# Second pieces' weights copied by ScalarE, and a separate order for the last steps of a transformer block kernel

### What is the reference?

```python
mod = (silu(c) @ wmod).reshape(8, 6, 1, 128)
sa, ca, ga, sb, cb, gb = (mod[:, n] for n in range(6))
ga, gb = (sign(g) * maximum(abs(g), 0.25) for g in (ga, gb))   # sign(0) is 1
h = layernorm(x) * (1 + ca) + sa
x = x + ga * attention(h, w_q, w_k, w_v)      # causal, rope, 16 interleaved "heads" only in the projections
h = layernorm(x) * (1 + cb) + sb              # [4096, 128] as rows
logits = h @ gate_w                           # [4096, 32]
ids, score = argmax(logits), sigmoid(max(logits))
shared = (silu(h @ sg_w) * (h @ su_w)) @ sd_w             # 128 -> 256 -> 128
routed = for each row: (silu(s @ rg_w[id]) * (s @ ru_w[id])) @ rd_w[id], s = h * score
x = x + gb * (shared + routed)
```

### Which lines change?

ScalarE copies the second pieces' weights from the experts' weights that are in SBUF already, to the same six spare buffers; SyncE's loads of them are gone. The steps after the last block's attention have their own order on each engine: the shared expert's products use four banks in place of two, the last three blocks' down weights are multiplied by the gate first (on GpSimd), so the product is added without a gating pass, the last block uses Silu in place of Tanh and two VectorE operations, and the last two blocks' down products, additions and scatters go by halves. The number and place of matmuls without use ahead of and after the tables differ. Closed tail rows are blanked at 64-row places of their own behind the sorted rows, which takes two more sort steps.

```diff
-SPARES_FROM = 12
+SPARES_FROM, SPARES_EACH, SPARES_AHEAD = 9, 3, 3
...
+AWAKE_BEFORE_TABLE, AWAKE_AFTER_TABLE = 6, 2
 
...
+FIRST_STEP = -2
+LAST = NB - 1
+HALVED = LAST - 1
+GATED = LAST - 2
...
+    made = [(kind, k) for b in range(FIRST_STEP, NB) for kind, k in step(b) if 0 <= k < NB]
+    return {use: n for n, use in enumerate(made + list(drain))}
...
-    ("n2", b - 1)])
+    ("n2", b - 1)], [("p2", LAST), ("p3", LAST), ("h2", LAST - 1), ("n2", LAST), ("h2", LAST)])
...
-SORT_STEPS = 3 + (E.bit_length() - 1) + 17
+DRAIN_USES = [
+    ("down", LAST - 2), ("s0", LAST - 1), ("s1", LAST - 1), ("s2", LAST - 1), ("s3", LAST - 1), ("down0", LAST - 1),
+    ("s0", LAST), ("down1", LAST - 1), ("s1", LAST), ("s2", LAST), ("s3", LAST), ("down0", LAST), ("down1", LAST)]
+DRAIN_BANKS = [0, 1, 2, 3]
...
 def product_of(kind, b):
 
-    return use_of(kind, b, Q_USES)
+    if (kind, b.k) in Q_USES:
+        return use_of(kind, b, Q_USES)
+    n = DRAIN_USES.index((kind, b.k))
+    bank = DRAIN_BANKS[n % len(DRAIN_BANKS)]
+    return bank, products_in(bank, n)
+def products_in(bank, drained=len(DRAIN_USES)):
+    in_drain = sum(DRAIN_BANKS[n % len(DRAIN_BANKS)] == bank for n in range(drained))
+    return (uses_of_bank(Q_USES, bank) if bank < 2 else 0) + in_drain
...
+        gated_sd = carver(qkt[:, 0].rearrange("p a t -> p (a t)"))(LAST + 1 - GATED, FC * D)
+        last_act_t = carver(qkt[:, 1].rearrange("p a t -> p (a t)"))(2, FC * T // 2)
...
+        q_full = [sem(f"q_full{n}") for n in range(4)]
+        q_out = [sem(f"q_out{n}") for n in range(4)]
...
         BT = bank[0:2]
-        BQ = bank[2:4]
...
-                    if k >= E + SPARES:
-                        load_spare(k, k + 1)
...
-            def load_spare(first, end):
...
-                    for n, w in enumerate((rg_w, ru_w)):
-                        of = w.rearrange("e p (h n) -> (e p h) n", h=FC)[bass.ds(expert, FC * D)]
-                        sp.dma_start(spare[:, n * F:(n + 1) * F].rearrange("p (h n) -> p h n", h=FC),
-                                     of.rearrange("(p h) n -> p h n", h=FC)).then_inc(landed_in, 16)
-                    of = rd_w.rearrange("e f n -> (e f) n")[bass.ds(expert, FC * D)]
-                    sp.dma_start(spare[:, 2 * F:].rearrange("p (c n) -> p c n", c=FC),
-                                 of.rearrange("(c p) n -> p c n", p=P)).then_inc(landed_in, 16)
...
-                if e >= SPARES_FROM and (e - SPARES_FROM) % 3 == 0 and (e - SPARES_FROM) // 3 < SPARES:
-                    k = E + (e - SPARES_FROM) // 3
-                    load_spare(k, k + 1)
...
                     pool.wait_ge(pos_done, b.k + 1)
-                    bk, before = product_of("down", b)
+                if j == 0 or (j == 2 and b.k >= HALVED):
+                    bk, before = product_of(down_uses(b, j), b)
...
+            def drain():
+                last = At(LAST)
+                pool.wait_ge(s_full, TILES * LAST)
+                for n in range(LAST + 1 - GATED):
+                    nc.gpsimd.tensor_tensor(gated_sd[:, n].rearrange("p (c n) -> p c n", c=FC), w_sd[:, :, :],
+                                            tok[:, GATED + n, 0:1, C_GATE:C_GATE + D].broadcast_to([P, FC, D]), ALU.mult
+                                            ).then_inc(sd_gated, 1)
+                for j in range(TILES):
+                    scatter(last + -3, j)
+                rstd_of(last, 1)
+                for b in range(GATED, NB):
+                    for j in range(TILES):
+                        scatter(At(b), j)
 
             pool.wait_ge(ids_made, 1)
             batches(step)
+            drain()
 
...
                 if before:
                     pe.wait_ge(q_out[bk], before)
+                elif bk >= 2:
+                    pe.wait_ge(exp_done, NB * TILES)
...
+                if b.k >= GATED:
+                    pe.wait_ge(sd_gated, b.k - GATED + 1)
+                for j in range(first, end):
                     for ch in range(FC):
-                        last = nc.tensor.matmul(to[:, j * D:(j + 1) * D],
-                                                sh_act_t[:, j // 2, ch, (j % 2) * P:(j % 2 + 1) * P], w_sd[:, ch],
+                        half = last_act_t[:, j // 2].rearrange("p (c t) -> p c t", c=FC) if b.k == LAST else sh_act_t[:, j // 2]
+                        w = gated_sd[:, b.k - GATED, ch * D:(ch + 1) * D] if b.k >= GATED else w_sd[:, ch]
+                        last = nc.tensor.matmul(to[:, j * D:(j + 1) * D], half[:, ch, (j % 2) * P:(j % 2 + 1) * P], w,
                                                 start=(ch == 0), stop=(ch == FC - 1))
                 last.then_inc(full, 1)
 
+            def half_down(b, half):
+                for ch in range(FC):
+                    bk, before = product_of(f"s{half * FC + ch}", b)
+                    pe.wait_ge(q_out[bk], before + 1)
+                to, full = product_bank(f"down{half}", b)
+                down_of(to, b, half * TILES // 2, (half + 1) * TILES // 2, full)
             def stay_awake(n):
 
-                pe.wait_ge(exp_done, NB * TILES)
+                pe.wait_ge(x2_done, NB)
                 for _ in range(n):
-                    nc.tensor.matmul(BS[0][:, :], ident, cosines, start=True, stop=True)
+                    nc.tensor.matmul(BY[:, :], ident, cosines, start=True, stop=True)
 
             def table_rows():
...
-                if b.k == NB + 2:
-                    stay_awake(AWAKE_BEFORE_LAST)
...
+            def drain():
+                last = At(LAST)
+                values(last, 1)
+                probs_turned(last, 2)
+                route(last + -1)
+                probs_turned(last, 3)
+                values(last, 2)
+                values(last, 3)
+                rank(last + -1)
+                shared_down(last + -2)
+                shared_up(last + -1, 0)
+                rows_again(last + -1)
+                shared_up(last + -1, 1)
+                shared_up(last + -1, 2)
+                second_t(last)
+                shared_up(last + -1, 3)
+                route(last)
+                half_down(last + -1, 0)
+                rows_again(last)
+                shared_up(last, 0)
+                rank(last)
+                half_down(last + -1, 1)
+                shared_up(last, 1)
+                shared_up(last, 2)
+                shared_up(last, 3)
+                half_down(last, 0)
+                half_down(last, 1)
...
-            stay_awake(AWAKE_AFTER_LAST)
+            drain()
+            stay_awake(AWAKE_BEFORE_TABLE)
             table_rows()
+            stay_awake(AWAKE_AFTER_TABLE)
...
-                    pe.wait_ge(spare_in[overflow(b) % SPARES], 48 * (overflow(b) // SPARES + 1))
+                    pe.wait_ge(spare_made, 2 * (overflow(b) + 1))
...
+                if b.k == LAST:
+                    nc.scalar.activation(sh_silu[:, n % 2], BQ[bk][:, 0:T // 2], ACT.Silu).then_inc(tanh_done, 1)
+                    return
...
                 for n in range(1, NB // 2):
                     gates_out(n)
...
+                last = At(LAST)
+                scaled_out(last + -2)
+                exponentials(last, 2)
+                probs_out(last, 1)
+                shared_tanh(last + -2, 2)
+                second_out(last + -1)
+                exponentials(last, 3)
+                shared_tanh(last + -2, 3)
+                probs_out(last, 2)
+                probs_out(last, 3)
+                shared_tanh(last + -1, 0)
+                sigmoid_exp(last + -1)
+                shared_tanh(last + -1, 1)
+                scaled_out(last + -1)
+                shared_tanh(last + -1, 2)
+                second_out(last)
+                shared_tanh(last + -1, 3)
+                sigmoid_exp(last)
+                scaled_out(last)
+                for n in range(2 * FC):
+                    shared_tanh(last, n)
...
+            def second_experts(first, end):
+                if first == 0:
+                    act.wait_ge(expert_done, EXPERT_STEPS)
+                    act.wait_ge(s_routed_w, 16 * 2 * E // 8)
+                    for landed in s_down_w:
+                        act.wait_ge(landed, 16)
...
+            def copy_up(o):
+                if o >= SPARES:
+                    act.wait_ge(c_dfull, E + o - SPARES + 1)
+                nc.scalar.copy(spare_w[:, o % SPARES, 0:2 * F], w_gu_flat[:, bass.ds(at[o] * (2 * F // (FC * D)), 2 * F)]
+                               ).then_inc(spare_made, 1)
+            def copy_down(o):
+                nc.scalar.copy(spare_w[:, o % SPARES, 2 * F:], w_down_flat[:, bass.ds(at[o], FC * D)]).then_inc(spare_made, 1)
...
+                if b.k < E:
+                    turn, rest = divmod(b.k - SPARES_FROM, SPARES_EACH)
+                    if b.k == SPARES_FROM - 1:
+                        second_experts(0, SPARES)
+                    elif 0 <= turn < SPARES and rest == 0:
+                        copy_up(turn)
```

(143 more changed lines are left out.)

### What does the profiler show before the change?

The page is one execution under the profiler, slowest core; times in us unless marked ns, Lnnn a source line. Parts: engine busy times, 40 slices in busy tenths (PEclk is TensorE's granted clock), DMA queues, the critical chain, the costliest instruction groups (busy, mean ns, idle before and its releaser), DMA issues.

```text
span 272.9 us, 5200 instructions
## 1 busy us (share of the span) xinstructions
PE 238.4 (87%) x1548; PEld 187.0 (69%) x1548; DVE 185.4 (68%) x651; ACT 104.2 (38%) x291; POOL 117.3 (43%) x139
## 2 busy tenths in 40 slices
PE   1689999999999999999999969998985799999550
PEld 1435686869779688697787857546984699876330
DVE  2643679899999999999888897652652255654240
ACT  2025545454472463543727243004431244334220
POOL 1331436341323735734445077250552456575340
PEclk9995999999999999999999999999998899999996
DMA  6999999999000110111129034238666899533400
GB/s 160 302 342 356 319 313 348 345 289 299 1 2 1 59 60 8 67 44 59 60 91 311 23 116 147 89 116 259 173 183 197 259 309 323 150 92 107 115 15 7
DMA packets 35740, 44.47 MB, mean 163 GB/s; under 512 B 4269, under 2 KB 30905, under 8 KB 35705
## 3 DMA queue, kind: packets, MB, share of 16 engines
q1 hardware_dynamic: 32376, 35.64, 43.9%
q0 software_dynamic: 3328, 8.41, 8.5%
HBM read 29.13 MB, written 17.01 MB: 169 GB/s over the span
## 4 chain that ended last, share of the span: by engine, by line
PE 54%; DVE 12%; SPq 11%; DMA 9%; issue 7%; ACT 2%; POOL 2%; POOLq 0%; DVEq 0%
PE bank L699 11%; PE bank L788 7%; PE bank L742 6%; PE bank L720 5%; DMA out<-tok 4%; PE bank L800 4%; SPq L492 4%; PE bank L729 3%; SPq L486 3%; PE bank L706 3%; DMA tok<-sorted_rows 2%; PE bank L928 2%; SPq L415 2%; PE bank L664 2%; PE bank L936 2%
## 5 line engine op out<-in xcount | busy, mean ns | idle before, releaser
L637 POOL DMA_INDIRECT out<-tok x40 | 39.4, 984 | 45.3 <-DVE tok L1457 37.6
L1446 DVE TENSOR_TENSOR tok<-tok,bank 128x256 f32<-128x256 f32 x40 | 16.8, 420 | 35.0 <-ACT tok L1136 21.1
L591 POOL TENSOR_TENSOR arena<-arena 128x512 f32<-128x512 f32 x16 | 20.3, 1268 | 46.4 <-issue 36.8
L604 POOL DMA_INDIRECT sorted_rows<-tok,pos_all x32 | 32.0, 1001 | 12.5 <-issue 7.6
L699 PE MATMUL bank<-arena,w_qk 128*128 128x512 f32 x64 | 34.7, 650 | 1.3 <-ACT arena L1009 0.9
L928 PE MATMUL bank<-tok,w_gu 128*128 128x128 f32 x256 | 34.9, 280 | 0.0
L788 PE MATMUL bank<-ht,w_sgu 128*128 128x256 f32 x128 | 33.0, 383 | 1.7 <-DVE sh_act_t L1315 1.0
L928 PEld LDWEIGHTS bank<-tok,w_gu 128*128 128x128 f32 x256 | 32.0, 196 | 0.2
L742 PEld LDWEIGHTS bank<-arena 128*128 128x128 f32 x160 | 21.3, 191 | 7.2 <-issue 6.5
L1239 DVE TENSOR_TENSOR arena<-bank,tab 128x512 f32<-128x512 f32 x32 | 21.7, 678 | 6.3 <-PE bank L699 6.2
L1136 ACT ACTIVATE tok<-bank 128x256 f32<-128x256 f32 x40 | 15.4, 384 | 25.7 <-PE bank L928 19.1
(11 more groups left out here) (142 smaller groups left out, 461.9 us busy)
## 6 DMA issues: line engine op xcount, KB each, us to landing
sorted_rows<-w_gu SPq DMA_DIRECT2D x1, 6352.5 KB, 24.4
tok<-sorted_rows SPq DMA_DIRECT2D x32, 192.5 KB, 4.0
w_gu<-in_L_ffn_routed_gate_w SPq DMA_DIRECT2D x4, 1024.0 KB, 13.0
w_gu<-in_L_ffn_routed_up_w SPq DMA_DIRECT2D x4, 1024.0 KB, 12.0
tok<-in_L_attn_x SPq DMA_DIRECT2D x8, 256.0 KB, 5.1
sorted_rows<-sorted_rows SPq DMA_DIRECT2D x16, 96.2 KB
tok<-sorted_rows SPq DMA_DIRECT2D x16, 96.2 KB, 2.5
arena<-in_L_ffn_routed_gate_w SPq DMA_DIRECT2D x8, 128.0 KB, 2.6
```

What stands on the lines that cost most here:

```text
L591: nc.gpsimd.tensor_tensor(qkt[:, b.k % 2, m], rope_parts[:, 2 * m], rope_parts[:, 2 * m + 1], ALU.add).then_inc(rot_done, 1)
L604: nc.gpsimd.indirect_dma_start(out=sorted_rows, out_offset=bass.IndirectOffsetOnAxis(ap=pos_all[:, b.k, j:j + 1], axis=0), in_=tok[:, b.k, ...
L637: nc.gpsimd.indirect_dma_start(out=out_rows, out_offset=bass.IndirectOffsetOnAxis(ap=rows_in[:, o.k % RING, C_NUM:C_NUM + 1].bitcast(I32), ...
L1446: V.tensor_tensor(dest, r_silu[:, b.k % 2], RU[b.k % 3][:, F:2 * F], ALU.mult).then_inc(c_act, 1)
```

### How long did it take before?

| | before |
|---|---|
| median of three runs | 275.83 us |
| profiled execution's own time | 274.73 us |
| its span | 272.9 us |
| TensorE busy | 238.4 us (87%) |
| VectorE busy | 185.4 us (68%) |
| ScalarE busy | 104.2 us (38%) |
| GpSimd busy | 117.3 us (43%) |
| TensorE busy, 200 to 208 us | 4.31 of 8 us |
| TensorE busy, 256 to 264 us | 5.37 of 8 us |
| ScalarE busy, 216 to 224 us | 3.24 of 8 us |
| mean share of the DMA engines, 216 to 232 us | 0.97 to 0.98 |
| granted TensorE clock, 208 to 216 us / 216 to 264 us | 0.79 / 1.00 of full speed |

### Did it help?

Change in run time: -4.5%.

The changed kernel took 263.44 us (median of four runs, 263.04 to 264.33) beside 275.91 us for the kernel before on the same chip: a ratio of 0.9547, 95% interval 0.9501 to 0.9594. It is faster by 12.5 us. The profiled execution's span is 261.2 us, against 272.9.

A forecast was written before the change was run, and what follows sets the result against it. Two stretches bound the kernel: the serial end of the token steps, and the expert part, where SyncE's issue feeds TensorE. 6.5 + 4.4 + 2.7 + 1.7 = 15.3 us off 275.8, likeliest 260 us, range 254 to 267.

The forecast's parts named there:

- SyncE's issue ahead of load 16, and the clock's dip, 4.4 us: Expert part: two passes of weight loads, one holding SyncE's queue 1.87 us, precede row load 16; with clock dip, 4.4 us.
- the last two overflow blocks' buffers, 2.7 us: Overflow blocks: the last two wait for buffers, load at 248.44, block at 257.87; early row loads return some 2.7 us.
- less weight traffic returns 1.7 us of scatter waits: Expert part: VectorE waits for output scatters behind saturated DMA; less weight traffic returns perhaps 1.7 of 3.2 us.
- 6.5 us at the end of the token steps: Last block's down product, gating, addition and scatters, before the first row load: halves, no gating, fewer waits save 6.5 us.
- Four banks and moved scatters: End of token steps: four banks, and four scatters moved into GpSimd's idle time before 156 us, remove some 2 us of waits.
- Steps on ScalarE's copies and the sort: Expert part: copies of about 0.78 and 0.38 us, mostly hidden; two longer sort steps end before the rows land.
- The rival that new waits drop the clock: Over twelve expert blocks and more, new waits drop TensorE's clock, costing 18 us, ending near 278 us; chance of slower 0.03.

### Why the prediction came out as it did

The forecast was 260 us (254 to 267); measured were 263.4. The direction and range held. It forecast 15.3 us and 12.5 came. Of its four terms one held in size and cause, two came near their size with another make-up (3.9 us for 4.4, 1.1 for 1.7), and the largest was far too large (3.7 for 6.5).

**Main cause of the outcome: SyncE no longer loads second pieces' weights.** With these loads put back and all else changed, the kernel took 271.83 us, 8.4 us more than without them, so they carry most of the 12.5 us. In profiled executions the part after the first load of sorted rows is 7.4 us longer with them; most of the rest is a chance dip of TensorE's clock. Two mechanisms carry it. First, SyncE's queue feeds rows to TensorE, and two passes of loads stand in it ahead of the rows of expert block 16. From the first row load to the turning of these rows it took 4.4 us longer with the real loads and 4.0 with whole loads to unused memory. With loads of 512 bytes it took 2.7 us longer, of which 0.9 is a longer hold of the queue that isn't theirs. So issue alone is worth some 1.9 us. Most of the remainder is that block 16's rows, issued right behind whole loads, were read 3.96 us after their issue in place of 2.53. Second, the last two passes wait for a buffer that an overflow block must give back, and row loads stand behind them: 29.71 us from the first overflow product to the end with real loads, 26.81 with as much traffic and no such wait. The Trainium skill, page "DMA: Bandwidth & Descriptors", section "Anatomy of one DMA — SWDGE (gpsimd) path", says that DMA engines do not wait on semaphores and that a wait happens on the issuing sequencer. The section tells of loads from GpSimd; on SyncE's queue the trace agrees, with a wait of 6.2 us in it.

**Step "SyncE's issue ahead of load 16, and the clock's dip, 4.4 us".** The two traces differ by 3.9 us there, and putting the real loads back costs 4.4. The size held, the make-up only in part, so the agreement is partly luck. The step counted two holds of the queue (3.7 us) and a dip of TensorE's clock (0.7). The first hold was passed on; the second was partly hidden behind TensorE's work on block 15, and the late landing of block 16's rows came in its place. The dip cost nothing at this point: before the change TensorE ran at a granted clock of 0.79 from 208 to 216 us, but then still waited 1.85 us for block 16's rows.

**Step "the last two overflow blocks' buffers, 2.7 us".** 3.0 us between the traces, 2.9 by experiment. Held.

**Step "less weight traffic returns 1.7 us of scatter waits".** 1.1 us went in that stretch (blocks 16 to 31), and the trace before shows them as blocks that ran late around VectorE's wait of 1.69 us for an output scatter. But with full weight traffic back the stretch still took 25.40 us (25.31 after, 26.43 before), and VectorE waited 0.9 us for output scatters in place of 4.1. So the wait was as read, and the reason for its going isn't shown to be the traffic. What it is stays open; the blanked tails' other place in DRAM wasn't tried, and chance in one execution isn't ruled out.

**Step "6.5 us at the end of the token steps".** This one missed by most of the gap. The first row load came 3.7 us earlier, and all of the change but the loads gave 4.1 us of time, with about 1 us of that in the stretch just told. Two terms were mis-sized.

- The last blocks' products, additions and scatters go by halves. The prediction counted two scatters (2.5 us), half a product (1.0) and half an addition (0.35), 3.85 us. These overlap. GpSimd issues the last four scatters 1.26 us apart from the first addition on, and that row of scatters, not the last product, now sets the end. So halving gives only the interval between the two additions, which end at 172.64 and 174.65 us: 2.0 us. With scatters held until both halves were added, the way from the last block's statistics to the first row load took 26.75 us, beside 24.82 in two kernels whose clock dipped alike: 1.9 us more.
- Four banks and moved scatters were to take 2 us of waits. Gating's 0.71 us and the halves' 2.0 leave 1.0 of 3.7 us for them. The new order on ScalarE scales block 6's rows ahead of the last block's modulation, and TensorE stood idle for 2.49 us before routing. With the pair exchanged this part was 1.1 us shorter. That gain didn't reach the end in the profiled execution (262.97 us by median).

The prediction named no cost for Silu's table load. It took 1.28 us on the path of the last activations. With Tanh in Silu's place the first row load came at the same distance from the last block's statistics (24.05 against 23.98 us), so at this place Silu's saved VectorE operations and its table load cancel. The Trainium skill, page "ScalarE: Activation LUTs", section "What ACT_TABLE_LOAD costs", gives about 1283 ns for the load, as measured, and a drain of about 1380 ns more. No such drain shows here: the activation before ended at 167.93 us, the load ran from 167.95, Silu began at 169.25.

**Steps on ScalarE's copies and the sort.** Forecast were 0.78 and 0.38 us a copy, mostly hidden; they took 0.61 and 0.40, and the trace puts no wait of TensorE down to one. What the prediction left out is the reading of experts' numbers ahead of the first copy: ScalarE stood 1.51 us where it does that, TensorE waited 0.24 us for the rows that came late by it, and SyncE set the pace by block 16. The longer sort ended at 180.55 us, ahead of the rows, as forecast. TensorE waited 1.3 us for it, though, and read the first rows 3.2 us after their load was issued, where it took 2.5 us before; this doesn't show at the end either, for the same reason.

**The rival that new waits drop the clock** over the expert blocks, for 18 us, didn't come: TensorE's granted clock was 1.00 from 184 us to its last product. The dip came elsewhere and was small. At the end of the token steps the clock fell after the 2.49 us wait in four of six profiled executions that have it, and that cost 0.8 to 2.3 us.

### What carries over to other kernels?

Count the time for which a queue is held, not only the bytes that it moves: three loads and their register load held a feeder 1.86 us, and 1.49 us when the loads were tiny. Then ask what else comes late: rows issued right behind whole loads landed 1.4 us later, and part of a hold can hide behind work that its consumer still has. A load that must wait for a buffer should never stand ahead of loads that needn't. When work is split so that a consumer that works through it piece by piece can start sooner, the gain is the interval between the parts' completions, and not the consumer's own time that now overlaps with the rest of the work.

### What did the runs show of the hardware?

TensorE's clock fell from full speed to half (2.4 to 1.2 GHz) after a wait of 2.5 us, in some executions of the same steps and not in others. Stretches after the change (columns: us, PE, PEld, DVE, ACT and POOL busy, granted clock, DMA share, GB/s):

```profile
160.00:164.00 4.00, 1.51 (x11) 1.06 (x9) 2.56 (x10) 2.35 (x7) 2.34 (x3) 1.00 0.44 163
164.00:168.00 4.00, 3.37 (x29) 3.10 (x29) 3.28 (x12) 1.40 (x6) 0.79 (x1) 1.00 0.03 9
```

The same stretches in the kernel with only SyncE's issue put back, whose token part is the same program:

```profile
160.00:164.00 4.00, 1.49 (x10) 1.04 (x8) 2.91 (x11) 2.36 (x7) 2.72 (x3) 0.91 0.44 162
164.00:168.00 4.00, 4.00 (x20) 4.00 (x21) 1.88 (x7) 0.20 (x1) 0.00 (x0) 0.50 0.10 37
```

From the last block's statistics to the first row load it took 26.24 us in place of 23.98, so 2.3 us went to the clock ahead of any edit. In the kernels with loads back and with traffic back the clock of the second stretch was 0.64 and 0.57 and the cost 0.8 us; with scatters after both halves it was 0.68; with Tanh it stayed at 1.00, and with ScalarE's steps exchanged, where the wait is gone, also. A comparison of whole times within 2 us of each other is thus unsafe here; the stretches between landmarks told the causes.

SyncE's queue varies too. The fourth pair of blankings, two copies of 64 rows within DRAM in every kernel, held it from 1.28 to 2.40 us in the eight profiled executions, and one row load held it for 1.68 us in place of 0.57. A stretch in which this queue sets the pace is therefore uncertain by about 1 us from a single trace.
